# Routing weights of a mixture-of-experts layer: spread over partitions by DMA instead of a selector matmul

### What is the reference?

```python
x = x + 0.5 * ffn(layernorm(x))
x = x + attention(layernorm(x))         # 16 heads of 8, causal
x = x + 0.5 * ffn(layernorm(x))

def ffn(xt):                            # xt: 2048 tokens x 128
    gates = softmax(xt @ Wg.T)          # 16 experts of 64 hidden rows
    scores, inds = top_k(gates, 2); scores /= sum(scores)
    y = sum over the two chosen experts e of score_e * (silu(xt @ Wgate_e) * (xt @ Wup_e)) @ Wdown_e
    shared = (silu(xt @ Ws_gate.T) * (xt @ Ws_up.T)) @ Ws_down.T      # 256 hidden rows
    return y + sigmoid(xt @ Wsg.T) * shared
```

### What was edited?

The weights are no longer split into three bfloat16 parts and spread by a matmul. They are transposed as float32 into `cT` (17 rows of 512), stored to a DRAM tensor `crows`, and loaded from there, one row broadcast to 64 partitions, two loads for each block, into a ring of four tiles in SBUF (`cb`). The product with the weights reads that tile instead of a PSUM bank. The selector, its set-up on GpSimd, and four VectorE instructions of `weigh` are gone. The front work of the next chunk is placed one to five blocks earlier, so that its weights are ready at block 8 of the chunk before. On the SyncE queue the pads go after the first four blocks' weights, and the stack transfers of the first pass stand among the weight loads.

```diff
+        cT = sb("cT", [NR, 2, CH])
+        cb = hid[:, 8:8 + CSLOTS, :]
+        crows = nc.dram_tensor("crows", [2, NCH, NR, CH], F32, kind="Internal").ap()
...
+            def store_c(k, c):
+                sp.wait_ge(ffn_sems[k]["cT_ready"], c + 1)
+                sp.dma_start(crows[k, c, 0:E, :], cT[0:E, c % 2, :]).then_inc(ffn_sems[k]["c_stored"], 16)
+                sp.dma_start(crows[k, c, E:NR, :], cT[E:NR, c % 2, :]).then_inc(ffn_sems[k]["c_stored"], 16)
+
+            def load_c(k, c, f):
+                g = c * NF + f
+                ge(sp, ffn_sems[k]["h_ready"], g - CSLOTS + 1)
+                if f == 0:
+                    sp.wait_ge(ffn_sems[k]["c_stored"], (c + 1) * 2 * 16)
+                for m in range(2):
+                    row = min(2 * f + m, E)
+                    sp.dma_start(cb[m * MH:(m + 1) * MH, g % CSLOTS, :], crows[k, c, row:row + 1, :].broadcast_to([MH, CH]))\
+                        .then_inc(c_loaded[k][g % CSLOTS], 16)
...
-            store_parts(0)
-            sp.wait_ge(parts_stored, NQ * 16)
-            load_stack(0, 0, (0,))
-            store_parts(1)
-            sp.wait_ge(parts_stored, CB * NQ * 16)
-            load_stack(0, 0, (1,))
+            store_c(0, 0)
+            for f in range(4):
+                load_c(0, 0, f)
+            sp.wait_ge(pads_done, 1)
+            for stack, value in ((Qs, 0), (Ks, 1)):
+                sp.dma_start(stack[ROWS:P, :, :, :, :].rearrange("r n c h t -> r (n c h) t"),
+                             pads[:, value, :].unsqueeze(1).broadcast_to([P - ROWS, NQ * CB * HQ, CH])).then_inc(pads_loaded, 16)
+
+            for f in range(4, NF):
+                load_c(0, 0, f)
+            store_c(0, 1)
+            for f in range(NF):
+                load_c(0, 1, f)
+            for c in range(CB, NCH):
+                store_c(0, c)
+                for f in range(NF):
+                    if f == 8:
+                        store_parts(c - CB)
+                    load_c(0, c, f)
+                sp.wait_ge(parts_stored, (c - CB + 1) * NQ * 16)
+                load_stack(0, 0, (c - CB,))
...
             for c in range(NCH):
+                store_c(1, c)
+                if c == 0:
+                    sp.wait_ge(pv_done, NN * NU)
+                for f in range(NF):
+                    load_c(1, c, f)
...
                     for t in range(TC):
-                        ins = pe.transpose(ps[0:3 * NR, bank, 0:CH // 2].bitcast(BF16)[:, t * P:(t + 1) * P],
-                                           cp[:, t, :, :].rearrange("p a r -> p (a r)"), identb[:])
+                        ins = pe.transpose(ps[0:NR, bank, t * P:(t + 1) * P], cf[:, t, :], ident[:])
...
-                def weights(self, g):
-
-                    if g < 0:
-                        return
-                    s, (c, f) = self.s, divmod(g, NF)
-                    if f == 0:
-                        pe.wait_ge(s["cT_ready"], c + 1)
-
-                    ge(pe, s["h_ready"], g if c_bank(self.use, g) == c_bank(self.use, g - 1) else g - 1)
-                    pe.matmul(ps[:, c_bank(self.use, g), :], sel[:, f, :], cT[:, c % 2, :], start=True, stop=True)\
-                        .then_inc(s["c_psum"], 1)
...
-                            self.weights(c * NF + f - 1)
                             self.down(c * NF + f - 3)
                             if c + 1 < NCH:
-                                if f == 2:
+                                if f == 1:
                                     self.turn_x(c + 1)
+                                if f == 3:
+                                    self.logits(c + 1)
                                 if f == 4:
-                                    self.logits(c + 1)
-                                if f == 5:
                                     self.turn_logits(c + 1)
+                                if f == 7:
+                                    self.turn_weights(c + 1)
...
-                    dve.wait_ge(s["c_psum"], g + 1)
+                    dve.wait_ge(c_loaded[self.use][g % CSLOTS], (g // CSLOTS + 1) * 2 * 16)
                     ge(dve, s["hl_ready"], g - 1)
-                    dve.tensor_tensor(hid_h[:, f % 2, :], ps[:, c_bank(self.use, g), :], su[:, g % 3, :], ALU.mult).then_inc(s["h_ready"], 1)
+                    dve.tensor_tensor(hid_h[:, f % 2, :], su[:, g % 3, :], cb[:, g % CSLOTS, :], ALU.mult).then_inc(s["h_ready"], 1)
```

More of the change, by code:

```diff
@@ L108 @@
 NLAST = ((NN - 1) * NU + 1) * HQ
-G_BANK, U_BANKS, C_BANK, EXTRA_BANK, Y_BANK, FRONT_BANK, SIDE_BANK = 0, (1, 2), 3, 4, 5, 6, 7
+G_BANK, U_BANKS, EXTRA_BANK, Y_BANK, FRONT_BANK, SIDE_BANK = 0, (1, 2), 4, 5, 6, 7
+CSLOTS = 4
 O_BANK, A_BANKS, ST_BANKS = 0, (1, 2, 3, 4), (5, 6, 7)
@@ L129 @@
 SECOND_Y = {(CB, 0): 0, (CB, 4): 1, (NCH - 1, 4): 2}
-def c_bank(use, g):
-    extra_free = g // NF < CB if use == 0 else g // NF >= CB
-    return EXTRA_BANK if extra_free and g % 2 else C_BANK
 def st_bank(i):
@@ L184, in macaron @@
         ident = sb("ident", [P, P])
-        identb = sb("identb", [P, P], BF16)
-        sel = sb("sel", [3 * NR, NF, P], BF16)
         iota_e = sb("iota_e", [P, E])
@@ L210, in macaron @@
         cf = sb("cf", [P, TC, NR])
-        cr = sb("cr", [P, TC, NR])
-        cp = sb("cp", [P, TC, 3, NR], BF16)
-        cT = sb("cT", [3 * NR, 2, CH], BF16)
+        cT = sb("cT", [NR, 2, CH])
         Qs = sb("Qs", [P, NQ, CB, HQ, CH], BF16)
@@ L258, in macaron @@
         const_step = sem("const_step")
-        ident_done, iota_done, sel_done = sem("ident_done"), sem("iota_done"), sem("sel_done")
+        ident_done, iota_done = sem("ident_done"), sem("iota_done")
         pads_done = sem("pads_done")
@@ L267, in macaron @@
         FFN_SEMS = ("ve_ready", "pow_done", "xn_ready", "xT_psum", "xTh_ready", "xTl_ready", "lgT_psum", "lgT_ready",
-                    "lg_psum", "lg_read", "dz_ready", "th_ready", "cp_ready", "cT_psum", "cT_ready",
-                    "g_psum", "u_psum", "c_psum", "sg_ready", "su_done", "h_ready", "hh_ready", "hl_ready",
+                    "lg_psum", "lg_read", "dz_ready", "th_ready", "cf_ready", "cT_psum", "cT_ready", "c_stored",
+                    "g_psum", "u_psum", "sg_ready", "su_done", "h_ready", "hh_ready", "hl_ready",
                     "h_used",
@@ L272, in macaron @@
         ffn_sems = [{n: sem(f"{n}{k}") for n in FFN_SEMS} for k in range(2)]
+        c_loaded = [[sem(f"c_loaded{k}{n}") for n in range(CSLOTS)] for k in range(2)]
         bqs_ready = sem("bqs_ready")
@@ L383, in _ @@
             for c in range(NCH):
+                store_c(1, c)
[3 more added lines that the diff above has]
+                    load_c(1, c, f)
+                    if f == 8 and c >= CB:
+                        done = {CB: 0, NCH - 1: 1}[c]
+                        sp.wait_ge(ffn_sems[1]["y_added"], done + 1)
+                        sp.dma_start(out_v[:, done * TC:(done + 1) * TC, :], xs(done)).then_inc(out_stored, 16)
+            for c in range(CB, NCH):
                 sp.wait_ge(ffn_sems[1]["y_added"], c + 1)
@@ L417, in _ @@
             pool.memset(pads[:, 1, :], 1.0).then_inc(pads_done, 1)
[L418 to L426, removed]
             pool.wait_ge(high_parts, 4)
@@ L516, in evac_cT @@
                     act.wait_ge(self.s["cT_psum"], c + 1)
-                    act.activation(cT[:, c % 2, :], ps[0:3 * NR, bank, 0:CH // 2].bitcast(BF16), ACT.Copy)\
+                    ge(act, self.s["c_stored"], (c - 1) * 2 * 16)
+                    act.activation(cT[:, c % 2, :], ps[0:NR, bank, :], ACT.Copy)\
                         .then_inc(self.s["cT_ready"], 1)
@@ L539, in run @@
                             if c + 1 < NCH:
-                                if f == 3:
+                                if f == 2:
                                     self.evac_xT(c + 1)
-                                if f == 5:
+                                if f == 4:
                                     self.evac_lgT(c + 1)
+                                if f == 6:
+                                    self.tanh(c + 1)
+                                if f == 8:
+                                    self.evac_cT(c + 1)
                             before(c, f)
@@ L546, in run @@
                                 self.silu(c, f)
-                            if f == 1 and (c or not weights_out):
+                            if f == 1 and c == 0 and not weights_out:
                                 self.evac_cT(c)
@@ L550, in run @@
                             after(c, f)
-                            if f == 7 and c + 1 < NCH:
-                                self.tanh(c + 1)
                     self.high_h(NCH * NF - 2)
@@ L703, in turn_x @@
                     pe.wait_ge(self.s["xn_ready"], c + 1)
+                    ge(pe, self.s["cT_ready"], c)
                     for t in range(TC):
@@ L718, in turn_weights @@
                 def turn_weights(self, c, bank=FRONT_BANK):
-                    pe.wait_ge(self.s["cp_ready"], c + 1)
```

(35 more changed lines are left out.)

### What does the profiler show before the change?

How to read it: one execution, slowest core, us unless ns; L and a number is a source line. 1 busy time by engine, 2 the same in 40 slices (tenths; PEclk the granted TensorE clock), 3 DMA queues, 4 the chain that set the end, 5 groups by cost and what they waited for, 6 DMA issues and landing times.

```text
span 554.1 us, 8248 instructions
## 1 busy us (share of the span) xinstructions
PE 495.1 (89%) x2680; PEld 249.5 (45%) x2680; DVE 414.5 (75%) x1283; ACT 305.2 (55%) x641; POOL 181.5 (33%) x182
## 2 busy tenths in 40 slices
PE   1699999889787808999999999999998999999996
PEld 0466556546443202333333333333343666666663
DVE  4959697947748806999999999999855678685752
ACT  3344446435334505777777777777767544444442
POOL 6465345413425200212121212121321335354443
PEclk9999999979988767999999999999999999999998
DMA  8840000300313140010101010000000000000000
GB/s 237 176 95 0 1 2 0 90 11 1 96 78 77 78 124 19 2 69 23 68 21 69 22 64 25 3 1 3 1 2 1 1 1 1 0 21 20 1 20 19
DMA packets 17647, 21.38 MB, mean 39 GB/s; under 512 B 2308, under 2 KB 15044, under 8 KB 17604
## 3 DMA queue, kind: packets, MB, share of 16 engines
q1 hardware_dynamic: 17604, 20.86, 13.2%
HBM read 12.79 MB, written 4.19 MB: 31 GB/s over the span
## 4 chain that ended last, share of the span: by engine, by line
PE 66%; DMA 7%; DVE 6%; SPq 5%; ACT 2%; POOL 2%; issue 1%; POOLq 0%; ACTq 0%; DVEq 0%
PE ps L893 11%; PE ps L880 11%; PE ps L861 10%; PE ps L698 6%; PE ps L700 5%; PE ps L699 5%; PE ps L755 4%; PE ps L742 3%; SPq L344 3%; DMA Qs<-parts 3%; DMA Qs<-srow 3%; PE ps L758 2%; PE ps L756 2%; DVE m L1191 2%; ACT pr L677 1%
## 5 line engine op out<-in xcount | busy, mean ns | idle before, releaser
L677 ACT ACTIVATE pr<-ps 128x512 f32<-128x512 f32 (+3 forms) x384 | 159.9, 496 | 73.2 <-PE ps L880 72.6
L436 POOL TENSOR_TENSOR hl<-pr,hh 128x512 fp32r<-128x512 f32 x80 | 103.2, 1290 | 131.0 <-ACT hh L525 130.9
L880 PE MATMUL ps<-Qs,Ks 128*128 128x512 bf16 (+3 forms) x384 | 116.2, 336 | 16.4 <-DMA Qs<-srow 15.6
L1195 DVE CUSTOM_DVE_ANT_0 ps<-ps,mask 128x128 f32<-128x128 f32 (+3 forms) x256 | 121.7, 501 | 10.2 <-PE ps L861 9.0
L861 PE MATMUL ps<-Ks,Qs 128*128 128x512 bf16 (+3 forms) x384 | 118.3, 337 | 12.0 <-DMA Qs<-parts 8.1
L1191 DVE TENSOR_REDUCE m<-ps 128x1 f32<-128x512 f32 x128 | 87.7, 685 | 35.7 <-PE ps L861 35.7
L476 POOL TENSOR_SCALAR_AFFINE_SELECT pr<-pr 128x512 f32<-128x512 f32 x64 | 42.2, 659 | 198.7 <-ACT pr L677 198.7
L500 ACT ACTIVATE pr<-ps 128x512 f32<-128x512 f32 x80 | 47.8, 598 | 100.0 <-PE ps L700 99.1
L1098 DVE TENSOR_TENSOR pr<-ps,pr 128x512 f32<-128x512 f32 x80 | 55.2, 689 | 59.5 <-ACT pr L500 48.8
L893 PE MATMUL ps<-pr,Vs 128*9 128x512 f32 (+3 forms) x768 | 80.8, 493 | 2.4 <-ACT pr L677 1.8
L880 PEld LDWEIGHTS ps<-Qs,Ks 128*128 128x128 bf16 x384 | 36.0, 98 | 100.3 <-ACT pr L677 67.7
(11 more groups left out here) (124 smaller groups left out, 589.3 us busy)
## 6 DMA issues: line engine op xcount, KB each, us to landing
Ks<-parts SPq DMA_DIRECT2D x16, 288.0 KB
Qs<-parts SPq DMA_DIRECT2D x48, 96.0 KB
parts<-oT SPq DMA_DIRECT2D x16, 192.0 KB, 3.3
Qs<-pads SPq DMA_DIRECT2D x1, 1792.0 KB
Ks<-pads SPq DMA_DIRECT2D x1, 1792.0 KB
out_dram<-x SPq DMA_DIRECT2D x4, 256.0 KB, 2.3
x<-in_x SPq DMA_DIRECT2D x1, 768.0 KB, 10.5
oT<-in_w_gate SPq DMA_DIRECT2D x1, 640.0 KB, 5.2
```

Of the source, the lines that this page charges most:

```text
L436: pool.tensor_tensor(hl[:, g % 2, :], hid_h[:, g % 2, :], hh[:, g % 2, :].bitcast(F32), ALU.subtract)\
L677: act.activation(pr[:, U % NPB, h, 0:w], ps[:, st_bank(i), 0:w], ACT.Exp).then_inc(exp_done, 1)
L880: pe.matmul(ps[:, st_bank(i), 0:w], Ks[:, n, j // TC, h, (j % TC) * P:(j % TC + 1) * P], Qs[:, n, cc, h, CH - w:CH], start=True, stop=True ...
L1195: dve.tensor_tensor_reduce(out=ps[:, bank, 0:w], in0=ps[:, bank, 0:w], in1=mask[:, CH - w:CH], scale=1.0, scalar=-3e38, op0=ALU.add, op1=A ...
```

### How long did it take before?

| | |
|---|---|
| median time of 3 runs | 556.85 us (555.93 to 557.49) |
| span of the profiled execution | 554.1 us |
| TensorE (PE) busy | 495.1 us, 89% |
| VectorE (DVE) busy | 414.5 us, 75%; 25.3 of 30 us in the stretch 50 to 80 us |
| ScalarE (ACT) busy | 305.2 us, 55% |
| GpSimd (POOL) busy | 181.5 us, 33% |
| PE, selector matmul (L742) | 80 instructions |
| DVE, product with the weights (L1107) | 54.5 us, 80 instructions of 681 ns |
| pads, two transfers (L323) | 1792 KB each, issued from 13.4 us on |
| one chunk of one stack (L341, L344) | 288 KB and three times 96 KB |
| mean DMA rate over the span | 39 GB/s |

### Did it help?

Slower: a run takes 6.3% more time than it did.

The changed kernel takes 590.97 us (median of 4 runs, 588.47 to 593.39) against 556.39 us for the kernel before on the same chip: a ratio of 1.0628, 95% interval 1.0586 to 1.0669, so 6.3% or 34.6 us slower. The profiled execution has a span of 591.1 us (554.1 us before) and a mean granted TensorE clock of 0.914 (0.962 before).

What follows compares the result with a forecast made beforehand. Both feed-forward passes were taken as bound by TensorE. A gain of 26 us less 8 for blocked products left 18; 20 us for the queue and perhaps 1 for the clock gave 556.85 - 18 + 21 = 560 us, range 547 to 575.

Steps and rivals of the forecast that it cites:

- gain of 26 us at TensorE: Feed-forward passes: removing the selector matmul, 0.32 us from its start to the next, from all 80 blocks saves up to 26 us.
- loss by blocked products: VectorE's weight product, now reading two SBUF tiles, stands still while GpSimd works, up to 1.1 us each; 8 us lost.
- loss by the queue: One DMA queue: pads delay the fifth block's weights 12 us; with first stores and loads and later stack loads, 20 us.
- 3 were allowed: Start of the first pass: the first store and load of the weights cost about 3 us more before it.
- some 8 us for the stores, loads and stack transfers: Queue latencies: about 3 us before the first pass, about 2 at the second, some 3 for later stack loads into attention.
- the strongest way to the other side: Queue interleaves pads and weight loads, products precede GpSimd's work; nearly 26 us stay, less some 8: 539 us. Faster: 0.33.

### Why was the prediction wrong?

**The cause of the outcome.** The change costs 34.6 us because three of its side effects, of 14 to 19 us each, outweigh what the missing matmul gives. With all three undone the kernel took 539.58 us, 51.4 us below the changed 590.97 us and 17.8 us below the kernel before. Undone one at a time in the changed kernel, they gave back 16.1 us (the product's operand in PSUM: 574.92 us), 15.8 us (the front work placed as before: 575.18 us) and 14.6 us (the pads sent in 16 pieces: 576.37 us). That is 46.4 us; the other 5 us are hardly more than the 4.9 us over which the changed kernel's own runs spread, and stay open. Put into the kernel before, the earlier placement alone cost 19.2 us (575.85 us) and two SBUF operands alone 14.2 us (570.84 us). The two kernels with the front work placed as before use the weights of the chunk before from the second chunk on; one that uses its own would have to wait for their store and load, so 539.58 us shows what the parts cost and is not a time that a complete kernel has reached.

**The step that failed: a term that was not there.** The prediction summed a gain of 26 us at TensorE, a loss by blocked products and a loss by the queue, and got 560 us. It said nothing of the front work of the next chunk, which the diff places one to four blocks earlier (not up to five; the turn of the weights moves most). The runs show 15.8 to 19.2 us in its place. The routing of the next chunk is one chain through three engines: logits on TensorE, their eviction on ScalarE, their turn on TensorE, the comparison on VectorE, tanh on ScalarE, weights on VectorE, their turn on TensorE, eviction on ScalarE. Before, ScalarE took its tanh after the silu of block 7, one block and more after VectorE's comparison, and it waited for it once, 4.6 us at the start. In the change it takes it ahead of the silu of block 6, directly behind the comparison of block 5, and waited seven times, 35.9 us in all (in the longest of these, 18.5 us, the pads were what everything waited for). With only this placement in the kernel before, ScalarE waited 15.5 us for the comparison and 18.8 us for the turned weights, TensorE 10.9 us for the weights themselves. Every such wait stands in the in-order stream ahead of a block's own work. The last chunk of the second pass, which has no next chunk to prepare, took 22.5 us with either placement, while the three before it took 1.9 to 3.3 us longer each. The forecast had a way to see it: on the diff, which wait of ScalarE and TensorE moves ahead of a silu or an up product, and how many blocks lie between the producer and it.

**The blocked product: right mechanism, about half the size.** The prediction said that an operation with two SBUF operands stands still while GpSimd works, that a product can lose up to 1.1 us, and that 8 us would be lost at the end. The products went from 681 to 1169 ns, 39 us of VectorE's time, and the loss at the end was 14.2 us (put into the kernel before) or 16.1 us (taken out of the changed one). Of the 52 products that took longer than 0.75 us in the changed kernel's trace, 50 ended 0.54 to 0.56 us after GpSimd's subtraction ended. The Trainium skill has this in "SBUF — State Buffer", section "Who interferes with whom": a VectorE instruction with two SBUF inputs contends with a GpSimd instruction that reads SBUF. The Trainium skill calls the shared port pair there an exclusive lock, and says that the order of issue decides which of the two is held. The traces agree: a product issued 0.17 us behind GpSimd's subtraction took 1.67 us against 0.68 us, a subtraction that began 0.22 us behind a VectorE operation with two SBUF operands (115.71 us) took 2.15 us against 1.29 us, and the mean of all 80 was 0.68 us once one operand was in PSUM. The 8 us had no count of blocked products behind them, and the trace of the kernel before could have given one. There 38 of the 80 products started 0.11 to 0.19 us after GpSimd's subtraction. The reason is in the timeline: in an undisturbed stretch the product starts 1.37 us after the start of ScalarE's silu, and the subtraction 1.2 us after it, by way of ScalarE's rounding, which follows the silu. So the collision is a fixed phase of the pipeline and not chance.

**The queue: right, a little too small.** The fifth block's weights, wanted near 38 us, were said to arrive near 50 us behind the pads, a loss of 12 us. The product was held from 38.6 to 55.1 us (16.55 us), and sending the pads in pieces gave 14.6 us. The trace has the DMA engines at 172 to 186 GB/s in that time, against the 190 assumed, and between 45 and 55 us no compute engine did anything. The pads were issued at 29.0 us, so pads and load together took 26 us and not the 19 assumed. The first product started at 27.7 us in place of 26.1, 1.7 us later where 3 were allowed.

**The gain: the number came out by luck.** The prediction took 0.32 us a block, the distance from the selector matmul's start to the next, in all 80 blocks: 26 us, less some 8 us for the stores, loads and stack transfers. 18 us would be left with the three effects undone, and 17.8 us were. But that is two misses that cancel. Where TensorE sets the pace, the matmul cost more than 0.32 us, since the starts on both sides of it are wider too. Timeline of TensorE, the kernel before around the selector matmul at 95.09, then the kernel with the three effects undone:

```profile
94.77 0.39 PE L700 MATMUL ps<-xTh,wul 128*128 128x512 f32 x1
...
95.74 0.40 PE L756 MATMUL ps<-hh,wdl 128*128 128x512 f32 x1
```

```profile
514.59 0.40 PE L729 MATMUL ps<-xTh,wul 128*128 128x512 f32 x1
514.82 0.40 PE L772 MATMUL ps<-hh,wdh 128*128 128x512 f32 x1
515.06 0.39 PE L773 MATMUL ps<-hh,wdl 128*128 128x512 f32 x1
```

From the last up product to the second down product it is 0.97 us with the selector matmul between and 0.47 without: 0.50 us a block. The second pass kept most of that, 111.8 to 95.2 us from its first to its last product. The first pass kept almost nothing: there TensorE waited for the attention's stacks until 113.5 and 153.8 us, as before, and only its wait grew, from 8.1 to 15.3 us. The 539 us that the prediction gave as the strongest way to the other side rest on the same sum.

**The sum again.** To the 560 us come 16 to 19 us for the placement, 6 to 8 us more for the blocked products and 3 us more for the pads: 585 to 590 us, against 590.97 measured.

### What carries over to other kernels?

When a diff brings a result forward so that a slow path (here a store and a load through DRAM) has time, list for every in-order engine which wait has moved ahead of the steady work, and count the blocks of slack between producer and consumer before and after. Here the earlier placement alone cost 19.2 us, more than the 17.8 us that the missing instruction was worth. Moving an operand from PSUM to SBUF is no free choice for VectorE when GpSimd reads SBUF in every block: look at the phase of the two instructions in the trace and count how many would collide, since a fixed phase repeats the same collision in block after block. Urgent small loads should not be issued behind megabytes in the same queue; with the same bytes in pieces between them, the waits for the weights fell from 20.9 to 4.7 us. And read the worth of an instruction from the whole distance between its neighbours with and without it, not from its own start to the next.

### What did the runs show of the hardware that was not expected?

A product with two SBUF operands is no slower by itself: unblocked ones took 0.67 to 0.69 us (one 0.75), as with one operand in PSUM (0.68 us). All of the difference is blocking. GpSimd lost little: its subtraction's mean rose from 1.29 to 1.32 us only (the longest took 2.15 us), so it was nearly always VectorE that was held.

A 51-row bfloat16 matmul between float32 ones widened three distances between starts, to 0.32, 0.32 and 0.33 us, where without it they are 0.23 to 0.24 us. Why is not shown.

TensorE can pay twice for a pause. After the 17 us in which it stood still behind the pads, the granted clock was 0.51 in the window from 45 to 55 us and 0.63 in the next, and the matmuls started 0.42 us apart (58.04, 58.46) in place of 0.23 us, which is the lower of the two levels, 1.2 GHz. It happened after short pauses too. TensorE stood still for 2.29 us before 477.77, went on at 0.24 us, and from 478.74 to 481.7 its matmuls started 0.42 us apart; so they did until 516.1 after another 2.29 us before 512.74. But after 2.13 us before 551.94 and 2.00 us before 73.51 the granted clock stayed at 1.00 (changed kernel, timeline of TensorE):

```profile
478.50 0.43 PE L723 MATMUL ps<-xTl,wgh 128*128 128x512 f32 x1
...
478.74 0.62 PE L724 MATMUL ps<-xTh,wgl 128*128 128x512 f32 x1
...
479.16 0.63 PE L722 MATMUL ps<-xTh,wuh 128*128 128x512 f32 x1
...
479.58 0.63 PE L723 MATMUL ps<-xTl,wuh 128*128 128x512 f32 x1
...
551.94 0.61 PE L746 MATMUL ps<-ident,cf 128*17 128x128 f32 x4 [2.13 <-DVE cf L1098]
...
552.63 0.40 PE L723 MATMUL ps<-xTl,wgh 128*128 128x512 f32 x1
...
552.86 0.39 PE L724 MATMUL ps<-xTh,wgl 128*128 128x512 f32 x1
```

So a pause of some 2 us can cost its own length and then some 3 us at half speed, but need not. The mean granted clock over the span was 0.914 in the changed kernel, 0.950 with all three effects undone and 0.962 before.
